# A graph layer on one core: the adjacency's first 512 rows multiplied while the rest is loaded

**Profile.** The page is one execution under the profiler, slowest core; times in us unless marked ns, Lnnn a source line. Parts: engine busy times, 40 slices in busy tenths (PEclk is TensorE's granted clock), DMA queues, the critical chain, the costliest instruction groups (busy, mean ns, idle before and its releaser), DMA issues.

```text
span 398.9 us, 6166 instructions
## 1 busy us (share of the span) xinstructions
PE 376.0 (94%) x2144; PEld 201.9 (51%) x2144; DVE 313.7 (79%) x612; ACT 188.9 (47%) x410; POOL 117.6 (29%) x253
## 2 busy tenths in 40 slices
PE   3569899999999999999999999999999999999995
PEld 3559754444454444445454445444544544454454
DVE  2866899899799887999878679967966796679246
ACT  1575976879876777867754133212211121113001
POOL 0495006688778235553511120400000000000000
PEclk9997999999999999999999999999999999999999
DMA  8999997022226431342254049921130122012203
GB/s 253 387 387 387 384 282 222 26 58 77 80 81 207 139 104 53 128 141 77 87 178 134 27 124 353 287 79 54 53 106 2 53 80 80 2 53 81 80 26 107
DMA packets 69567, 55.00 MB, mean 138 GB/s; under 512 B 2848, under 2 KB 58272, under 8 KB 69536
## 3 DMA queue, kind: packets, MB, share of 16 engines
q1 hardware_dynamic: 69536, 54.60, 42.9%
HBM read 39.91 MB, written 14.68 MB: 137 GB/s over the span
## 4 chain that ended last, share of the span: by engine, by line
PE 76%; DVE 15%; issue 3%; DMA 2%; ACT 2%; SPq 1%; DVEq 0%; ACTq 0%
PE ps L1273 11%; PE ps L1275 10%; PE ps L1274 10%; PE ps L1263 10%; PE ps L1258 10%; PE ps L1257 10%; PE ps L1171 4%; DVE S L861 4%; DVE stats L812 2%; DMA S<-in_adj_dram 2%; PE ps L1208 2%; DVE S L828 2%; PE ps L1309 2%; PE ps L1311 2%; PE ps L1310 2%
## 5 line engine op out<-in xcount | busy, mean ns | idle before, releaser
L1257 PE MATMUL ps<-S,hbuf 128*128 128x512 f16 x240 | 91.0, 379 | 0.6 <-ACT S L704 0.6
L1258 PE MATMUL ps<-S,hbuf 128*128 128x512 f16 x240 | 91.0, 379 | 0.0
L1263 PE MATMUL ps<-S,hbuf 128*128 128x512 f16 x256 | 76.1, 379 | 0.2 <-DVE S L861 0.2
L1275 PE MATMUL ps<-S,hbuf 128*128 128x512 f16 x152 | 57.6, 379 | 0.0
L1274 PE MATMUL ps<-S,hbuf 128*128 128x512 f16 x152 | 57.6, 379 | 0.0
L1273 PE MATMUL ps<-S,hbuf 128*128 128x512 f16 x152 | 57.6, 379 | 0.0
L744 ACT ACTIVATE g<-ps 128x512 f16<-128x512 f32 x31 | 18.3, 595 | 68.1 <-DVE ps L941 32.0
L683 ACT ACTIVATE ps<-hbuf,lnt 128x128 f32<-128x128 f32 x112 | 44.9, 449 | 5.8 <-DVE hbuf L818 5.8
L861 DVE SCALAR_TENSOR_TENSOR S<-S,dneg 128x512 f16<-128x512 f32 x54 | 40.2, 752 | 2.1 <-ACT S L704 1.6
L1263 PEld LDWEIGHTS ps<-S,hbuf 128*128 128x128 f16 x256 | 24.9, 98 | 30.7 <-DVE S L861 1.0
L1257 PEld LDWEIGHTS ps<-S,hbuf 128*128 128x128 f16 x240 | 23.4, 98 | 27.8 <-issue 1.1
(11 more groups left out here) (144 smaller groups left out, 697.4 us busy)
## 6 DMA issues: line engine op xcount, KB each, us to landing
S<-in_adj_dram SPq DMA_DIRECT2D x15, 1024.0 KB, 14.5
hbuf<-in_x_dram SPq DMA_DIRECT2D x64, 128.0 KB, 3.1
sums<-in_x_dram SPq DMA_DIRECT2D x32, 256.0 KB, 2.9
out_dram<-sums SPq DMA_DIRECT2D x31, 256.0 KB, 2.3
t_forms<-work SPq DMA_DIRECT2D x24, 256.0 KB, 3.0
S<-t_forms SPq DMA_DIRECT2D x5, 1024.0 KB, 9.8
S<-in_adj_dram SPq DMA_DIRECT2D x2, 512.0 KB, 13.5
S<-t_forms SPq DMA_DIRECT2D x1, 768.0 KB, 11.1
```

The costliest lines, as they stand in the source:

```text
L1257: nc.tensor.matmul(acc, hbuf[:, u, 0, at:at + P], l_hi(t), start=(i == 0), stop=False)
L1258: nc.tensor.matmul(acc, hbuf[:, u, 1, at:at + P], l_hi(t), start=False, stop=False)
L1263: last = nc.tensor.matmul(acc, hbuf[:, u, 0, at:at + P], l_lo(t), start=False, stop=(i == T - 1))
L1275: last = nc.tensor.matmul(acc, a_lo, b_hi, start=False, stop=ends)
```

**Starting point.**

| what | before |
|---|---|
| time, median of 3 | 400.68 us (400.52 to 400.69) |
| span of the profiled execution | 398.9 us |
| TensorE busy (PE) | 376.0 us, 94% |
| VectorE busy (DVE) | 313.7 us, 79% |
| ScalarE busy (ACT) | 188.9 us, 47% |
| GpSimd busy (POOL) | 117.6 us, 29% |
| PE busy, tenths in 40 slices | 3569899999999999999999999999999999999995 |
| DVE busy, same slices | 2866899899799887999878679967966796679246 |
| GB/s moved, first eight slices | 253 387 387 387 384 282 222 26 |

**Reference program.**

```python
h = jnp.maximum(_layernorm(x, axis=-1), 0.0)
HW = jnp.einsum('bnf,fo->bno', h, W)
A_norm = jax.nn.relu((adj + adj.T) * 0.5)
D = jnp.sum(A_norm, axis=1)
D_safe = jnp.where(D > 0, D, 1.0)
d_inv_sqrt = jnp.where(D > 0, D_safe ** (-0.5), 0.0)
DAD = d_inv_sqrt[:, None] * A_norm * d_inv_sqrt[None, :]
out = jnp.einsum('nm,bmo->bno', eye - DAD, HW)
return x + jax.nn.relu(out)
```

**Patch.** The ten steps take another order: the four with the first 512 rows and columns come first. With them the first four row tiles of S are whole, so they get degrees, a largest value and factors of their own (dneg0), and eight pieces (rows 0 to 511, two column groups) are split and multiplied between the later steps. When all degrees are known, ratio, the new scale over the early one, multiplies the four partial sums in PSUM (ScalarE) and the eight pieces in place (VectorE, nine operations), as later slots use these pieces again. GpSimd makes six of the early high halves. In the last four of the six mirrored steps ScalarE takes all mirrors, two more of each than before. Constants in slots are moved with it.

```diff
-DVE_MIRRORS = [(1, 3), (1, 3), (1, 3), (1, 3), (1, 3), (1, 3)]
+DVE_MIRRORS = [(1, 3), (1, 3), (), (), (), ()]
...
-DVE_HI = [13, 15, 18, 20, 25, 30]
+DVE_HI = [8, 13, 15, 18, 20, 25, 30]
+POOL_HI = [2, 3, 4, 5, 6, 7]
 LEAD = 6
 PAIR = 2
-IDLE_TURNS = (11, 6)
-STAT_BEHIND = (99, 1)
-FRONT_STEPS = (2, 3)
-FRONT_TURNS = 10
+IDLE_TURNS = 6
+FRONT_TURNS = 8
 G_AT = (0, 1)
 W_AT = (7, 10)
-TURNS = [(0, 8), (8, 16)]
+EARLY_PIECES = 8
+TURNS = [(0, 4), (4, 8), (8, 16)]
+RESCALE_AT = [14, 16, 17, 19, 21, 22, 24, 26, 28]
+DIAG_AT = (10, 11, 12, 14)
...
-    steps = [(0, 0), (0, 1), (1, 1), (0, 2), (1, 2), (0, 3), (1, 3), (2, 2), (2, 3), (3, 3)]
-    pairs = [s for s, (i, j) in enumerate(steps) if i < j]
-    done = {p: min(p + 1, len(steps) - 1) for p in pairs}
+    steps = [(0, 0), (1, 0), (2, 0), (3, 0), (1, 1), (1, 2), (1, 3), (2, 2), (2, 3), (3, 3)]
+    pairs = [s for s, (i, j) in enumerate(steps) if i != j]
+    LAST = len(steps) - 1
+    STRIP = G
...
-        row_tiles = [8, 9, 10, 11, 0, 1, 2, 3, 12, 13, 4, 5, 6, 7, 14, 15]
+        row_tiles = [0, 1, 2, 3, 8, 9, 10, 11, 4, 12, 5, 13, 6, 7, 14, 15]
...
+        def l_scale(t):
+
+            mt = piece_of(t)[0]
+            return dneg0[:, mt:mt + 1] if t < EARLY_PIECES else dneg[:, mt:mt + 1]
...
                 load_adj(i, j)
                 if s == 0:
                     sp.dma_start(w_raw, w).then_inc(w_in, 16)
-                if i < j:
+                    for u in range(EARLY):
+                        load_x(u)
+                if i != j:
                     load_adj(j, i)
...
+            def split_l_hi(t):
+
+                pool.wait_ge(d0_ready, 1)
+                if t >= SPARES:
+
+                    pool.wait_ge(l_lo_ready, t - SPARES + 1)
+                nc.gpsimd.tensor_scalar(l_hi(t), s_piece(t), l_scale(t), 1.0, ALU.mult, ALU.mult).then_inc(l_hi_pool, 1)
 
             for u in range(0, EARLY, LN_BATCH):
                 normalise(u)
-                for v in EARLY_LO.get(u, []):
-                    split_h_lo(v)
-
-            for tau in range(SLOTS):
+            for t in POOL_HI:
+                split_l_hi(t)
...
+            def rescale_acc(e):
+                nc.scalar.activation(ps[:, acc_bank(e), :], ps[:, acc_bank(e), :], ACT.Copy,
+                                     scale=ratio).then_inc(acc_rescaled, 1)
...
+            def relu_step(s):
                 for k in range(GRP):
                     relu_s(s, k)
-                    for p in mirrors_at[s]:
-                        if k not in DVE_MIRRORS[pairs.index(p)]:
-                            take_mirror(p, k)
-                for u in h_at.get(s - FRONT, []):
-                    split_h_hi(u)
+
+            def take_mirrors(s, ks=range(GRP)):
+                for k in ks:
+                    if k not in DVE_MIRRORS[pairs.index(s)]:
+                        take_mirror(s, k)
+
+            relu_step(0)
+            relu_step(1)
+            take_mirrors(1)
+            split_h_hi(0)
+            relu_step(2)
+            split_h_hi(1)
+            take_mirrors(2)
+            relu_step(3)
+            act.wait_ge(deg0_safe, 1)
+            nc.scalar.activation(deg0[:, 1, :], dsafe[:, 0:GRP], ACT.Sqrt).then_inc(deg0_root, 1)
+            take_mirrors(3, (0, 1))
+            split_h_hi(2)
+            act.wait_ge(d0_ready, 1)
+            split_l_hi(0)
+            split_l_hi(1)
+            take_mirrors(3, (2, 3))
+            relu_step(4)
+            split_h_hi(3)
+            relu_step(5)
+            take_mirrors(5)
+            relu_step(6)
+            relu_step(7)
+            take_mirrors(6)
+            relu_step(8)
+            relu_step(9)
+            take_mirrors(8)
             act.wait_ge(deg_safe, 1)
             nc.scalar.activation(deg[:, 1, :], dsafe[:], ACT.Sqrt).then_inc(deg_root, 1)
+            act.wait_ge(ratio_ready, 1)
+            act.wait_ge(early_done, 1)
+            rescale_acc(0)
+            rescale_acc(1)
             act.wait_ge(d_ready, 1)
-            for t in range(LEAD):
-                split_l_hi(t)
-            for tau in range(SLOTS):
+            for t in range(EARLY_PIECES, EARLY_PIECES + LEAD):
+                if t not in DVE_HI:
+                    split_l_hi(t)
+                if t == EARLY_PIECES + 2:
+                    act.wait_ge(early_done, 2)
+                    rescale_acc(2)
+                    rescale_acc(3)
+            for tau in range(EARLY_PIECES, SLOTS):
...
+            def rescale_l(n):
+
+                dve.wait_ge(early_done, 2)
+                if n < EARLY_PIECES - SPARES:
+                    mt, g = piece_of(n)
+                    both = L16[:, mt, 2 * g * WIDE:2 * (g + 1) * WIDE]
+                elif n < EARLY_PIECES:
+                    both = l_lo(n)
+                else:
+                    both = spare[:].rearrange("p i w -> p (i w)")
+                nc.vector.tensor_scalar(both, both, ratio, None, ALU.mult).then_inc(l_rescaled, 1)
...
+            for u in range(EARLY):
+                statistics(u)
+            add_step(0)
+            add_step(1)
+            take_mirrors(1)
+            add_step(2)
+            split_h_lo(0)
+            take_mirrors(2)
+            split_h_lo(1)
+            add_step(3)
+
+            D0, root0, y0, t0 = (deg0[:, i, :] for i in range(4))
...
+            nc.vector.tensor_scalar(dneg0[:], y0, scale0, -2.0 ** (L_EXP - 64), ALU.mult, ALU.mult).then_inc(d0_ready, 1)
+            dve.wait_ge(d0_ready, 1)
+            add_step(4, (0,))
+            split_l_lo(0)
+            add_step(4, (1,))
+            split_h_lo(2)
+            split_l_lo(1)
+            add_step(4, (2, 3))
+            split_l_lo(2)
+            split_h_lo(3)
+            add_step(5)
+            split_l_lo(3)
+            split_l_lo(4)
+            add_step(6)
+            split_l_lo(5)
+            add_step(7)
+            split_l_lo(6)
+            add_step(8)
+            split_l_lo(7)
+            add_step(9)
+            statistics(EARLY)
...
+            nc.vector.tensor_tensor(ratio, scale, unscale0, ALU.mult).then_inc(ratio_ready, 1)
...
+            split_l_hi(EARLY_PIECES)
             nc.vector.tensor_scalar(dpos[:], y, unscale, 2.0 ** (64 - L_EXP), ALU.mult, ALU.mult).then_inc(d_ready, 1)
-
-            for tau in range(SLOTS):
-                if tau == 0:
-
-                    for t in range(LEAD):
-                        split_l_lo(t)
-                        if t in STAT_BEHIND:
-                            statistics(EARLY + STAT_BEHIND.index(t))
-                        if t >= LEAD - GRP:
-                            take_diag(t - (LEAD - GRP))
-                    nc.vector.tensor_scalar(npos[:], dneg[:], -1.0, None, ALU.mult).then_inc(d_ready, 1)
+            for n in range(EARLY_PIECES, EARLY_PIECES + LEAD):
+                if n in DVE_HI[1:]:
+                    split_l_hi(n)
+                split_l_lo(n)
+                if n == EARLY_PIECES + 1:
+                    statistics(EARLY + 1)
+            nc.vector.tensor_scalar(npos[:], dneg[:], -1.0, None, ALU.mult).then_inc(d_ready, 1)
+
+            for tau in range(EARLY_PIECES, SLOTS):
                 for e in tiles_at(tau, G_AT):
                     split_g_lo(e)
                 if tau + LEAD in DVE_HI:
@@ -1087,11 +1210,13 @@
                     split_l_lo(tau + LEAD)
                 for e in tiles_at(tau, W_AT):
                     take_product(e)
-                for u in h_at.get(tau - H_LAG, []) if tau >= H_LAG else []:
+                for u in h_at.get(tau - H_LAG, []):
                     split_h_lo(u)
-                if tau < GRP:
-                    take_diag(GRP + tau)
-                for u in stat_at.get(tau, []) if tau else []:
+                if tau in DIAG_AT:
+                    take_diag(GRP + DIAG_AT.index(tau))
+                if tau in RESCALE_AT:
+                    rescale_l(RESCALE_AT.index(tau))
...
+                ends, again = i == T - 1 or s < 2 and i == GRP - 1, s < 2 and i >= GRP
                 if s < 2:
                     wait_l_hi(pe, t)
-                    if t == 0:
-                        pe.wait_ge(first_hi_ready, 1)
+                if s == 2 and i == 0:
+                    pe.wait_ge(l_rescaled, len(RESCALE_AT))
...
+                    if s < 2 and i == GRP:
+
+                        pe.wait_ge(acc_rescaled, e + 1)
...
+            def early(t):
+                if t == 0:
+                    pe.wait_ge(a_added, GRP * (STRIP - 1) + 2)
+                if t == GRP:
+                    pe.wait_ge(a_added, GRP * STRIP + 2)
+                products(*stage_rows[t])
+
+            turn_adj(0)
+            turn_adj(1)
+            keep_warm(1)
+            turn_mirror(1)
+            turn_adj(2)
+            keep_warm(2)
+            turn_mirror(2)
+            turn_adj(3)
+            turn_adj(4)
+            pe.wait_ge(max0_ready, 1)
+            pe.wait_ge(a_added, GRP * (STRIP - 1) + 1)
```

(134 more changed lines are left out.)

118 lines of the change are left out of this document (46 added, 72 removed).

**After the run.** The kernel now needs 3.0% more time.

| | before | after |
|---|---|---|
| time, median | 400.69 us (400.52 to 400.75, 4 runs) | 412.69 us (412.47 to 413.04, 4 runs) |
| ratio, 95% interval | | 1.030 (1.0286 to 1.0315) |
| span of the profiled execution | 398.9 us | 410.8 us |
| first product of the first piece made from all degrees | 60.37 us (piece 0) | 75.30 us (piece 8, the ninth) |
| end of slot 31 | 103.00 us | 114.80 us |

The account below looks back on a forecast made before the run. TensorE was taken as full almost from its first product on, with VectorE nearly full beside it. 10.2 us won, less 4.6 for the later ninth piece and 3.5 for VectorE, gave 2.1: 398.6 us, range 394.5 to 403.

Parts of the forecast that it names:

- What was moved: Part from 60.4 us: eight pieces, 48 products, take 10.2 us of TensorE work out of it, the most to be won.
- The start of the ninth piece: Front: TensorE's transposes, mirrors and products from about 34 us give 63.5, ScalarE's tail 65 us, 4.6 later than before.
- ScalarE's mirrors: End of the front: eight more mirrors on ScalarE, four after the last ReLU, about 1.5 us of new tail.
- The stage behind: After the ninth piece starts: VectorE holds TensorE for about 5 us where 1.5 are lost now, 3.5 more.
- VectorE's amount of work: Stretch to the last low half: some 36 us of VectorE work against 29.4 us of products, so VectorE holds TensorE.
- What is behind slot 31: Slices behind: TensorE stays full there, so what is won earlier, 2.1 us, stays.
- The strongest way to the other side: ScalarE and VectorE fall behind the load, ninth piece at 69 us, VectorE-bound behind, 403 us; slower by over 0.2%: 0.30.

**Why the prediction was wrong.**

The forecast was 398.6 us, faster; measured were 412.69, slower by 3.0%.

What was moved: right. Eight pieces with 48 products were said to be worth 10.2 us to the part behind; a full slot (one piece, six products) takes 1.295 us, so it is 10.36. The forecast had read 48 products into 10 us; 46.3 start in it.

The start of the ninth piece: wrong, and the step that failed. The ninth piece is the first that is made from all degrees. It was put at 65 us, by adding up TensorE's transposes and products from the arrival of the fourth step's data (63.5 us) and 1.5 us for ScalarE's mirrors. Measured was 75.30, 14.93 us later than the first product before, where 4.6 were forecast. This is the main cause of the outcome: the early work, put between the steps on engines that take their work in order, holds the steps up, and the delay is larger than the 10.36 us that were moved. The sum held only TensorE's work, as if the other two engines' work went on beside it. But a step of the front goes through TensorE, VectorE, ScalarE and for its mirror through TensorE and ScalarE again, each engine in a fixed order, and the early work was put between these steps on all of them.

- The new order of the steps costs nothing to the degrees in its trace: with it alone the degree chain (the sums of all rows, their largest value and the factors) started at 57.67 us, as before. (The median of that kernel was 402.31 us, 1.6 above before, with single executions from 400.68 to 403.78; what makes this is open.) With ScalarE taking eight more mirrors too, the chain started at 61.53, 3.9 us later. Some of that is the clock: in that trace the seventh step's 16 transposes took 3.57 us behind a wait of 3.48, in the other 1.94 behind 3.49. Between the executions of the two at full clock lie 2.1 us. ScalarE's mirrors were forecast at 1.5. (The forecast had four of the eight more mirrors behind the last ReLU. Four mirrors stand there, but two of them were ScalarE's already.)
- The rest of the change costs the other 10.9 us (72.41 - 61.53), and more if the half clock in the 61.53 is taken out. This is the early work above all: the first degree chain, the splits of eight pieces and their products; with it come two low halves of x that GpSimd made before and VectorE makes now. Most of the delay is there by the sixth step: with the new order and mirrors but no early work its transposes start at 35.55 us, in the changed kernel at 45.87. From there to the degree chain it is 26.0 and 26.5 us, though 3.5 of the 26.0 are a wait ahead of the seventh step, which the trace of the kernel with the order alone puts down to the data.
- It is not one wait. With the products of the eight pieces moved out of the way alone, the chain started 1.5 us earlier; with the first chain and the splits moved out of the additions' way alone, no earlier; with both, 2.6 us earlier, and 6.3 us of the chain of waits then ran through the early splits, which that edit had put as one block ahead of the seventh step's additions. So 8.3 us of the 10.9 (69.79 - 61.53) came back in no run. That the splits make them is read from that one trace; no run took the splits out of the front, and it stays open.

The stage behind, from the ninth piece to the end of slot 31: that it loses more than before was right, the size too small and its reason not borne out. It was said to lose 5 us where before lost 1.5, 3.5 more, for VectorE's amount of work. It lost 8.42 where before lost 1.19, 7.2 more: 4.44 us idle for the low half of one unit of x, 2.76 us at half clock behind that, 1.22 us later. VectorE was busy 34.9 us in the 36.4 to its last low half, near the 36 that were forecast (ten more items at 0.47 us are 4.7 and not 4, and 24 slots take 31.1 us at full speed and not 29.4). But its amount alone isn't the cause: with the nine rescalings (of the early pieces to the final scale) left out it had 2.3 us less to do in that stretch, and the time was 414.29 us, no better. Nor is the place of one item: with the statistics of unit 5 of x (a unit is 128 x 512 elements) earlier the same wait stood at 4.24 us (413.41), and with units 4 to 7 normalised and split earlier too it became other waits (418.27). From the ninth piece to the end of slot 31 it was 39.1 to 39.9 us in the changed kernel and in four with such edits. ScalarE, VectorE and GpSimd feed one another there. They were 81 to 96% busy in the changed kernel, but with units 4 to 7 earlier and no rescalings 77, 84 and 56%, and the stage still took 39.2 us. What sets its length stayed open.

What is behind slot 31: right. It was said that gains or losses stay; from there to the end it is 295.9 us before and 296.0 after.

The strongest way to the other side was named rightly in kind (ScalarE and VectorE fall behind, the ninth piece starts at 69 us, 403 us) but with the ninth piece 6 us and the end 10 us too early, and it was given the smaller chance.

Half clock was no term of the sum. Behind 4.4 us of standing still the granted clock was 1.2 GHz for 5.5 us. The Trainium skill, "TensorE: Matmul & The Clock Gate", section "Wait — 56ns, not 53.3ns?", gives 426.7 ns from one 512-column matmul to the next at 1.2 GHz and 215.7 at 2.4; this trace agrees, with 0.43 and 0.22 us.

**What to carry to other kernels.**

Work moved into a stretch where TensorE has gaps is not free because the gaps add up to enough: if the stretch is a round trip between engines in fixed order, place each item against the chain of waits of all of them, and ask what stands right behind it. Where engines feed one another, taking one wait away can show the next; try the removals together before calling any of them harmless. And time the reordering that makes room by itself first: here the order alone did not delay the chain in its trace, and handing ScalarE eight more mirrors cost 2.1 us between executions at full clock, before any early work. Look at the granted clock before two traces are subtracted: 3.9 us between two of them here held a stretch at half clock that only one had.

**What the runs showed of the hardware.**

- What a wait costs behind itself varies. TensorE's granted clock was down to 1.2 GHz behind 4.27 us of idling in the changed kernel and behind 3.68 us in the front of before (16 transposes in 3.65 us, not 1.75). Behind the same wait at the same place it was down in one kernel's trace and not in another's: 3.48 us with the new order and ScalarE's mirrors (granted clock 0.52 from 41.0 to 44.5 us), 3.49 us with the new order alone (1.00). Behind 2.82 us (units 4 to 7 earlier) four matmuls ran at full clock, and from 94.8 us on it was half; behind 2.99 us (products deferred) it stayed at 1.00. Behind 2.12 us at 118 us, in the first of these two, it was 0.50 from 120 to 122 us with TensorE busy throughout.
- Rescaling both float16 halves of a piece at once, 128 x 1024, takes VectorE as long as scaling 128 x 512 from float32 to float16: 480 and 475 ns. The Trainium skill, "VectorE: DVE Perf Modes", section "What auto-detection actually checks", has the mode of four results a cycle where an operation with a single source has all tensors 16-bit and in SBUF, and the mode of two where they are only in SBUF; these two rows agree with that, with twice the elements in the same time.
